# Window attention on half and quarter tiles of TensorE, with a new order of the row's work on ScalarE

### What is the reference?

```python
x = x + window_attention(_gn(x))      # the block that changes
x = x + conv3x3_then_1x1(_gn(x))
x = x + focal_modulation(_gn(x))
x = x + nearest_code(_gn(x))

# window attention: windows of 7*7 = 49 tokens, 4 heads of 16 channels
qkv = xw @ qkv_w + qkv_b                                   # xw: (windows, 49, 64)
attn = jnp.einsum('whqd,whkd->whqk', q, k) * hd ** (-0.5)
attn = jax.nn.softmax(attn + rel_bias[None], axis=-1)
out = jnp.einsum('whqk,whkd->whqd', attn, v)
out = out.transpose(0, 2, 1, 3).reshape(-1, N, C) @ proj_w + proj_b
```

### What does the change do?

The first stage is laid out anew. q goes to `q_t` with the images swapped between the partition halves, and q, k, the scores and v are made by matmuls of 64 rows, of one image each; q, k and the scores take quarters of the array (64 rows by 64 columns), v halves. Scores of the even windows come to lie at partitions 0 to 48 and of the odd at 64 to 112, so that each bank holds one image; the matmuls of a row's scores are 16 of 196 columns in place of 8. The transpositions are 32 of 49 rows in place of 16 of 98. The second copy of the tokens in `xw` is written by GpSimd (`twice`) and no longer by VectorE. There are four `xw`, two `k_heads` and two `q_t`; q and k are made three rows ahead in place of two. The values of a row's heads are weighed and copied out in the turn of the row itself, no longer in the turn after. `tail_work` has new places, the score bank also receives the weighed heads and another bank the projection; the bias of v is folded into the bias of the projection. On ScalarE q and k of row R + 3 stand between the copy of the weighed heads of row R and the exp of the second half of row R + 1.

```diff
             x_n = sb("x_n", [128, NPOS], ctx=ph)
             ctx_t = sb("ctx_t", [RPW, C, 2, JP], ctx=ph)
-            xw = [sb(f"xw{i}", [128, WPR, 2, TOK], ctx=ph) for i in (0, 1)]
-            q_diag = sb("q_diag", [128, WPR, 2 * TOK], ctx=ph)
-            k_heads = sb("k_heads", [128, WPR, NH, TOK], ctx=ph)
+
+
+            xw = [sb(f"xw{i}", [128, WPR, 2, TOK], ctx=ph) for i in range(4)]
+            q_t = [sb(f"q_t{i}", [128, WPR, TOK], ctx=ph) for i in (0, 1)]
+            k_heads = [sb(f"k_heads{i}", [128, WPR, NH, TOK], ctx=ph) for i in (0, 1)]
             v_heads = [sb(f"v_heads{i}", [2 * TOK, WPR, 128], ctx=ph) for i in (0, 1)]
-            prob = [sb(f"prob{i}", [2 * TOK, WPR, SC], ctx=ph) for i in (0, 1)]
-            prob_t = sb("prob_t", [2 * TOK, WPR, 2, 2 * TOK], ctx=ph)
-            top = [sb(f"top{i}", [2 * TOK, WPR * NH], ctx=ph) for i in (0, 1)]
-            total = [sb(f"total{i}", [2 * TOK, WPR * NH], ctx=ph) for i in (0, 1)]
-            inv = [sb(f"inv{i}", [2 * TOK, WPR * NH], ctx=ph) for i in (0, 1)]
+            prob = [sb(f"prob{i}", [LN, NWP, 2, SC], ctx=ph) for i in (0, 1)]
+            prob_t = sb("prob_t", [2 * TOK, NWP, 2, NH, TOK], ctx=ph)
...
-            CONV_AT = {(1, "B"): (0, 0, 6), (2, "A"): (0, 6, 9), (2, "B"): (1, 0, 3), (3, "B"): (1, 3, 9),
-                       (4, "B"): (2, 0, 6), (5, "A"): (2, 6, 9), (5, "B"): (3, 0, 3), (6, "B"): (3, 3, 9)}
-            CTX_AT = {(7, "B"): 0, (0, "A"): 1, (0, "B"): 2, (1, "A"): 3}
+            CONV_AT = {(1, "C"): (0, 0, 4), (2, "B"): (0, 4, 9), (2, "C"): (1, 0, 3), (3, "B"): (1, 3, 5), (3, "C"): (1, 5, 7),
+                       (4, "B"): (1, 7, 9), (4, "C"): (2, 0, 4), (5, "B"): (2, 4, 9), (5, "C"): (3, 0, 4), (6, "B"): (3, 4, 9)}
+            CTX_AT = {(7, "C"): 0, (0, "B"): 1, (0, "C"): 2, (1, "B"): 3}
...
-            qkv_bank, score_bank, tail_bank, turn_bank, head_bank = bank[0:2], bank[2:4], (bank[4], bank[6]), bank[5], bank[7]
+            qkv_bank, score_bank, tail_bank, turn_bank = bank[0:2], bank[2:4], (bank[4], bank[6]), (bank[5], bank[7])
+            head_bank, proj_bank = bank[2], bank[5]
...
+                def rescale(R, b, h, by, ready, done, op):
+                    rows = prob[b][:, 2 * h:2 * h + 2, :, :].rearrange("p i e (g k) -> p (i e g) k", g=NH)
+                    pool.wait_ge(ready, 2 * R + h + 1)
+                    pool.tensor_tensor(rows, rows, by[b][:, HSC * h:HSC * h + HSC].unsqueeze(2)
+                                       .broadcast_to([LN, HSC, TOK]), op).then_inc(done, 1)
+
+                def less(R, b, h):
+                    rescale(R, b, h, top, top_ready, less_top, ALU.subtract)
+
+                def scaled(R, b, h):
+                    rescale(R, b, h, inv, inv_ready, prob_ready, ALU.mult)
+
+                def twice(R, i):
+
+                    pool.wait_ge(xw_ready, R + 1)
+                    need(pool, v_done, R - 3)
+                    pool.sem_inc(passed, 1)
+                    pool.tensor_copy(xw[i % 4][:, :, 1, :], xw[i % 4][:, :, 0, :]).then_inc(twice_ready, 1)
...
+                        if not (last and r >= WPR - 2):
+                            twice(R + 2, r + 2)
+                        if not (last and r == WPR - 1):
+                            less(R + 1, 1 - b, 0)
+                            less(R + 1, 1 - b, 1)
+                        if r == WPR - 1 and third is not None:
+                            norm(third)
+                        if not (last and r == WPR - 1):
+                            scaled(R + 1, 1 - b, 0)
+                            scaled(R + 1, 1 - b, 1)
...
-                def qk(R):
-
-                    act.wait_ge(qk_done, 2 * R + 2)
-                    act.wait_ge(s_done, 4 * R + S0)
-                    for half in (0, 1):
-                        p = slice(C * half, C * half + C)
-                        act.activation(q_diag[p, :, TOK * half:TOK * half + TOK],
-                                       qkv_bank[0][p, 0:ROWPOS].rearrange("p (w n) -> p w n", n=TOK), ACT.Identity,
-                                       bias=q_bias[p, :], scale=float(HD) ** -0.5)
+                def qk(R, i):
+
+                    act.wait_ge(qk_done, R + 1)
+                    need(act, s_done, 2 * (R - 1))
+                    for image in (0, 1):
+                        p_out, p_in = (slice(C * m, C * m + C) for m in (image, 1 - image))
+                        act.activation(q_t[i % 2][p_out, :, :], qkv_bank[0][p_in, 0:ROWPOS].rearrange("p (w n) -> p w n", n=TOK),
+                                       ACT.Identity, bias=q_bias[p_in, :], scale=float(HD) ** -0.5)
                     for h in range(NH):
-                        ins = act.activation(k_heads[:, :, h, :],
+                        ins = act.activation(k_heads[i % 2][:, :, h, :],
                                              qkv_bank[1][:, 0:ROWPOS].rearrange("p (w n) -> p w n", n=TOK), ACT.Identity,
                                              bias=k_bias[:, h:h + 1], scale=head_mask[:, h:h + 1])
                     ins.then_inc(qk_ready, 1)
...
+                def turned(R, h):
+                    act.wait_ge(t_done, 2 * R + h + 1)
+                    for odd in (0, 1):
+                        act.activation(prob_t[:, 2 * h:2 * h + 2, odd, :, :],
+                                       turn_bank[odd][0:2 * TOK, 0:2 * SC].rearrange("p (i n q) -> p i n q", i=2, q=TOK),
+                                       ACT.Copy).then_inc(t_taken, 1)
+
+                def values(R, b):
+
+                    act.wait_ge(v_done, R + 1)
+                    act.sem_inc(passed, 1)
+                    for image in (0, 1):
+                        dst = v_heads[b][:, :, C * image:C * image + C].rearrange("p w (g e d) -> p w g e d", e=2, d=HD)
+                        src = qkv_bank[image][0:2 * TOK, :].rearrange("p (w g e d) -> p w g e d", w=WPR, e=2, d=HD)
+                        for e in (0, 1):
+                            ins = act.activation(dst[:, :, :, e, :], src[:, :, :, e, :], ACT.Identity,
+                                                 scale=v_mask[:, HD * e:HD * e + 1])
+                    ins.then_inc(v_taken, 1)
...
                 def heads_out(R):
                     act.wait_ge(o_done, R + 1)
+                    need(act, proj_done, R)
                     act.activation(att[:].rearrange("p (i w j) -> p w i j", i=WS, j=WS),
-                                   bank[7][:, 0:ROWPOS].rearrange("p (w i j) -> p w i j", i=WS, j=WS), ACT.Identity,
...
-                        front, ahead = not (last and r == WPR - 1), not (last and r >= WPR - 2)
-                        if not (isinstance(R, int) and R == 0):
-                            heads_out(R - 1)
+                        front, ahead = not (last and r == WPR - 1), not (last and r >= WPR - 3)
                         turned(R, 0)
                         if front:
                             values(R + 1, 1 - b)
+                            exps(R + 1, 1 - b, 0)
                         turned(R, 1)
-                        if front:
-                            exps(R + 1, 1 - b, 0)
+                        heads_out(R)
                         if ahead:
-                            qk(R + 2)
-                        turned(R, 2)
+                            qk(R + 3, r + 3)
                         if front:
                             exps(R + 1, 1 - b, 1)
...
-                def qk(R, b):
+                def qk(R, i):
                     pe.wait_ge(xw_ready, R + 1)
-                    if not isinstance(R, int) or R > 0:
-                        pe.wait_ge(v_taken, 2 * R)
-                    src = xw[b][:, :, 0, :]
-                    pe.matmul(qkv_bank[0][:, 0:ROWPOS], wq[:], src, start=True, stop=True).then_inc(qk_done, 1)
-                    pe.matmul(qkv_bank[1][:, 0:ROWPOS], wk[:], src, start=True, stop=True).then_inc(qk_done, 1)
-
-                def scores(R, groups=range(4)):
-
-                    pe.wait_ge(qk_ready, R + 1)
-                    for g in groups:
-                        pe.wait_ge(s_taken, 4 * R + g + 1)
-                        for e in (0, 1):
-                            w = 2 * g + e
-                            ins = pe.matmul(score_bank[g % 2][0:2 * TOK, SC * e:SC * e + SC], q_diag[:, w, :],
-                                            k_heads[:, w, :, :].rearrange("p h k -> p (h k)"), start=True, stop=True)
-                        ins.then_inc(s_done, 1)
-
-                def values(R, b):
-
-
+                    if isinstance(R, int) and R == 1:
+                        pe.wait_ge(qk_ready, 1)
+                    need(pe, v_taken, R - 1)
+                    pe.sem_inc(passed, 1)
+                    for image in (0, 1):
+                        p, other = (slice(C * m, C * m + C) for m in (image, 1 - image))
+                        pe.matmul(qkv_bank[0][other, 0:ROWPOS], wq[p, p], xw[i % 4][p, :, 0, :], start=True, stop=True)
```

(227 more changed lines are left out.)

48 lines of the change are left out of this document (17 added, 31 removed).

### Where does the old version spend its time?

How to read it: one execution, slowest core, us unless ns; L and a number is a source line. 1 busy time by engine, 2 the same in 40 slices (tenths; PEclk the granted TensorE clock), 3 DMA queues, 4 the chain that set the end, 5 groups by cost and what they waited for, 6 DMA issues and landing times. The chain is left out here.

```text
span 4694.5 us, 92049 instructions
## 1 busy us (share of the span) xinstructions
PE 3965.6 (84%) x30967; PEld 2545.8 (54%) x30967; DVE 3721.0 (79%) x7370; ACT 2168.0 (46%) x4132; POOL 2039.2 (43%) x1392
## 2 busy tenths in 40 slices
PE   3788889888888888984999999977888888888875
PEld 2666666666666666663777777743333333333431
DVE  4687787787777787873888888847888888988986
ACT  2655555555555555540444444433444344344431
POOL 2433343333333333430000000005888888888887
PEclk9899999999999999986999999988999899989986
DMA  2003322233333323323454545523333433443332
GB/s 57 15 30 67 60 59 52 63 71 71 71 71 71 71 60 65 66 50 80 128 139 133 140 134 137 139 60 68 73 60 60 86 73 59 75 70 73 59 59 44
DMA packets 623246, 354.73 MB, mean 76 GB/s; under 512 B 555008, under 2 KB 583680, under 8 KB 616576
## 3 DMA queue, kind: packets, MB, share of 16 engines
q1 hardware_dynamic: 509952, 323.92, 27.9%
q0 software_dynamic: 112896, 25.74, 6.3%
HBM read 241.46 MB, written 151.46 MB: 84 GB/s over the span
## 5 line engine op out<-in xcount | busy, mean ns | idle before, releaser
L1684 POOL DMA_INDIRECT y_out<-codes_d,code x768 | 1197.0, 1559 | 268.0 <-issue 182.7
L1118 PE MATMUL psum<-lev_hi,mats 112*112 112x448 f32 x2560 | 792.0, 392 | 33.6 <-DVE lev_lo L1233 29.1
L517 POOL TENSOR_TENSOR prob<-prob,top 98x784 f32<-98x784 f32 x256 | 385.2, 1505 | 754.2 <-DVE top L819 754.0
L1499 PE MATMUL psum<-codes,x_s 64*128 64x512 f32 x1536 | 500.4, 732 | 216.6 <-DVE code L1783 211.0
L524 POOL TENSOR_TENSOR prob<-prob,inv 98x784 f32<-98x784 f32 x256 | 384.5, 1502 | 473.9 <-DVE inv L830 473.9
L1783 DVE FIND_INDEX8 code<-best,psum 128x8 uint32<-128x512 f32 x784 | 534.4, 690 | 0.0
L1118 PEld LDWEIGHTS psum<-lev_hi,mats 112*112 112x112 f32 x2560 | 451.8, 179 | 148.3 <-issue 34.5
L1776 DVE MAX8 best<-psum 128x8 f32<-128x512 f32 x784 | 504.8, 684 | 21.0 <-PE psum L1502 19.3
L1118 PE MATMUL psum<-lev_lo,mats 112*112 112x448 f32 x1280 | 498.5, 389 | 0.0
L573 ACT ACTIVATE prob_t<-psum 98x392 f32<-98x392 f32 x512 | 258.5, 505 | 496.0 <-PE psum L667 495.9
L645 PE MATMUL psum<-k_heads,q_diag 128*98 128x196 f32 x2048 | 444.3, 354 | 44.2 <-issue 36.8
(11 more groups left out here) (179 smaller groups left out, 7373.7 us busy)
## 6 DMA issues: line engine op xcount, KB each, us to landing
bands_d<-parts_d SPq DMA_DIRECT2D x56, 756.0 KB, 11.7
mats<-bands_d SPq DMA_DIRECT2D x128, 245.0 KB
ctx_d<-ctx_t SPq DMA_DIRECT2D x16, 1792.0 KB, 11.2
x_in<-in_x SPq DMA_DIRECT2D x16, 1568.0 KB, 6.7
resid_d<-x SPq DMA_DIRECT2D x16, 1568.0 KB, 5.9
gated_d<-acc SPq DMA_DIRECT2D x64, 392.0 KB, 2.9
x_in<-resid_d SPq DMA_DIRECT2D x16, 1568.0 KB, 6.9
g_in<-gated_d SPq DMA_DIRECT2D x16, 1568.0 KB, 15.3
```

The lines of the kernel that those rows point to most:

```text
L517: pool.tensor_tensor(rows[h], rows[h], top[b][:, cols[h]].unsqueeze(2).broadcast_to([2 * TOK, HSC, TOK]), ALU.subtract).then_inc(less_top, 1)
L1118: ins = pe.matmul(bank[NB * l + h][0:RPW, 0:IH * RP], mats[l][b][:, part, o, :], x, start=(o == 0 and n == 0), stop=(o == NMAT[l] - 1 and ...
L1499: pe.matmul(banks[m], x_s[g % 2][p, k, :], codes[p, :], start=True, stop=False)
L1684: pool.indirect_dma_start(dst, None, codes_d, bass.IndirectOffsetOnAxis(ap=code[j % RING][m][:, 0:1], axis=0), compute_op=ALU.add).then_in ...
```

### How long did it take before?

| quantity | value |
|---|---|
| median of 3 runs | 4694.84 us |
| the profiled execution | 4696.24 us, span 4694.5 us |
| PE, DVE, ACT, POOL busy in the whole span | 3965.6, 3721.0, 2168.0, 2039.2 us |
| granted TensorE clock, mean of the span | 0.921 |
| mean of one, 1000 to 1252 us: exp of half a row (L569, ACT) | 882 ns |
| att out of PSUM (L579, ACT) | 620 ns |
| sum (L826) and reciprocal (L830) of half a row, DVE | 961 and 253 ns |
| window row written into xw (L807, DVE), two for a row | 662 ns |
| scaling of half a row (L524, POOL) | 1502 ns |
| scores (L645): 16 for a row | 355 ns |
| projection (L688): 2 records for a row | 491 ns |

### What was predicted before the run?

TensorE bounded the first stage before; afterwards one loop through the engines would: 13.4 us, 14.1 with hand-overs, plus 2.3 of tail work, 16.4 us a row against 15.75. That adds 83 us: 4770 us predicted, range 4640 to 4890.

### What happened to the run time?

New time over old: 1.1072, so slower.

The changed kernel takes 5198.95 us against 4695.29 us of the kernel before on the same chip: 1.1072 times as long, 95% interval 1.1053 to 1.1091. The profiled execution took 5199.29 us, its span 5197.6 us, with a mean granted TensorE clock of 0.796 instead of 0.921. The forecast was 4770 us (4640 to 4890): the side was right, the size about a seventh of what was measured (75 of 504 us).

What follows compares the result with a forecast made beforehand.

Steps and rivals of the forecast that it cites:

- The rows are tied into one loop: First stage: the new order makes every row go once through one loop, from one second-half sum on, 16.4 us a row.
- Its length at full clock: Loop of a row: terms 13.4 us, 14.1 with some ten hand-overs, 16.4 with 2.3 us of tail work.
- TensorE's terms in the sum: TensorE's work inside the loop: among others scores of the second half 0.8 us, values 1.9, projection 0.7, turning 1.0.
- TensorE would wait some 4 us a row: First stage: TensorE, with some 11.6 us of work a row, waits some 4 us in the 16.4 us loop.
- Nearly all because q and k stand in the loop: ScalarE order in the loop: q and k, 3.6 us, cause nearly all of the 83 us added.
- The strongest way to the other side: Values and transpositions on halves overlap like quarters: 1.5 us off the loop, 14.9 us a row, about 4590 us; faster 0.25.
- TensorE's saving would not shorten rows: First stage: TensorE's work falls from 13.6 to some 11.6 us a row, yet the loop makes the row 16.4 us.

### Why the forecast had the right side and a seventh of the size

The main cause of the 504 us by which the changed kernel is slower is TensorE's clock. The new order makes TensorE wait, 4.6 us in front of the scores in the turn whose timeline was read, the clock is then at 1.2 GHz when the work comes back, and that work lies in the loop that sets the length of the turn (one turn per row, eight to a pair of images, numbered 0 to 7). With useless matmuls in the waits of turns 2 to 7 and the order kept, the kernel fell from 5199 to 4892 us. Turns 3 to 6 averaged 14.0 us in the kernel before, 19.6 in the changed kernel and 15.4 with the waits filled: of the 5.6 us that they had grown, 4.2 are the clock and 1.4 the longer loop. The waits come from the order on ScalarE: with the exp of the second half in front of q and k, and nothing else changed, the kernel took 4797 us. Neither run undoes a tile.

Point by point:

- **"The rows are tied into one loop": right.** The forecast followed one chain, from the sum of one row's second half over bias, scores, values, projection, tail work, turning, copies, weighing, copy of the heads, q and k, exp to the next sum. The trace after shows it in that order.
- **Its length at full clock: nearly right, 0.5 to 1.4 us too long.** For a turn with two convolution groups in front of the turning the terms gave 13.4 + 0.7 + 1.4 = 15.5 us; at the full clock the turn measured 15.0 us. The turning was taken at 1.0 us and is 0.59, the values at 1.9 and are 1.6; the projection was taken at 0.7 and is 0.93. With five groups the terms gave 17.6 us, and turns 5 and 6 with their waits filled measured 16.2.
- **The step that failed: TensorE's terms in the sum were priced at the clock of the stage before.** The forecast said that TensorE would wait some 4 us a row, and then went on with 0.8, 1.9 and 0.7 us for scores, values and projection. That wait was right: TensorE idled 56 us of the 252 from 1000 to 1252 us, 4.4 us a turn. But behind a wait of 4.6 us the three took 1.56, 2.93 and 1.68 us, and the first convolution records 2.44 instead of 1.55. That is 3.7 us in one turn; on average the turns came out 504/128 = 3.9 us longer than before, where 0.65 was forecast (0.65 for 128 rows on 4695 us makes 4778, which the forecast put at 4770). The evidence was in the trace before: behind a stop of 5.9 us in the last turn of a pair the granted clock stood at 0.50 for the next 11 us. The Trainium skill says, in "TensorE: Matmul & The Clock Gate", section "What's actually happening", that "the default state is throttled, and activity releases the throttle", and in its section "HAM oscillation — how this bites in real kernels" it tells of a kernel whose clock falls back to the lower level in the wait for each slice of data. The trace agrees, with 0.50 in the stretch behind the wait and 1.00 in the same stretch once the wait was filled.
- **"Nearly all because q and k stand in the loop": right as the source, wrong as the price.** Putting q and k in front of exp adds their 3.6 us to the loop, but at the full clock it costs far less. Turns 3 to 6 average 15.4 us with q and k first and 14.2 us with exp first (with the long waits filled in both): 1.2 us. What holds the turns near 14 us then was not followed. Most of what the swap gives back is the clock it restores.
- **"The strongest way to the other side" (tiles overlapping better than assumed, 4590 us): the overlap came in part, the gain did not.** At the full clock values and turning were together 0.7 us shorter than assumed, not 1.5, and in the turn that was read 3.7 us of half clock covered it.
- **That TensorE's saving would not shorten rows: right for turns 2 to 6.** The forecast relieved TensorE of some 2 us a row (from 13.6 to 11.6; its own terms give 11.4). With exp first and useless matmuls in the waits of turns 4, 5 and 7, the kernel took 4626 us against 4698 us before on the same chip. Yet its turns 2 to 6 add up to 71.0 us (14.3, 13.9, 15.0, 13.9, 13.9), and before the change also to 71.0 (15.0, 13.7, 13.7, 14.9, 13.7). Its gain lies elsewhere. The last turn took 20.4 us against 23.6, with eight useless groups of four matmuls in it; and the first two pairs, of which the first has no convolution and no context work beside it, took 208 us together against 228 before. There the rows did get shorter, and no run parts the tiles from the order in this.

The last turn's gain hangs on the filler: with exp first and no filler it took 23.9 us. What stays open is how much the same filler would give the kernel before, which was not given it. The waits of turns 0 and 1 were not filled either, because the two PSUM banks that the filler writes hold context results then.

### To carry to other kernels

Before a change that takes work off TensorE is priced, look for the waits that it opens: if the remaining work stands on the path behind a wait, price it at both clock levels, and look in the trace before for a stretch where the clock has already fallen. When work is moved about in program order, write down the loop that passes through all engines once per turn and keep the longest step that nobody needs yet (here q and k of a row three turns ahead) out of it. A filler of useless matmuls is a cheap test of whether the clock or the chain makes the time; its length must be fitted to the gap at the full clock.

### What was not expected of the hardware?

Short waits were enough: in the kernel with exp in front of q and k a wait of 3.1 us in front of the scores, 0.6 us of turning after one of 0.9, was followed by scores at 1.56 us instead of 0.88. In the same order with only the last turn filled, one of 2.2 us, behind 8.1 us in which TensorE was busy for 7.9 at a clock of 1.00, was followed by values at 2.93 us instead of 1.60:

```profile
1040.32 1.35 PE L676 MATMUL psum<-k_heads,q_t 64*49 64x196 f32 x16 [2.22 <-DVE prob L862]
1041.60 2.93 PE L689 MATMUL psum<-wv,xw 64*98 64x64 f32 x32
```

Not every kind of work brought the clock back: where useless matmuls had been put into the waits of turns 0 and 1 too, 28 matmuls of 36 columns, each with a weight load of 128 columns, ran 12 us without a pause, and the granted clock stayed at 0.50. Its windows over that stretch:

```profile
1192.39:1204.50 12.11, 12.11 (x61) 12.04 (x59) 1.69 (x3) 0.88 (x2) 1.67 (x1) 0.50 0.00 1
```

Weight loads were under way for 12.04 us of it. And the 16 transpositions of 49 rows for half a row took 0.59 us, 37 ns each, where the forecast, from 2.2 us for a row's 16 of 98 rows before, had put them at 1.0 us.
